# Sixteen-head attention: six bfloat16 part products on 99 rows become three float32r part products on two row halves

**Trace summary.** The page is one execution under the profiler, slowest core; times in us unless marked ns, Lnnn a source line. Parts: engine busy times, 40 slices in busy tenths (PEclk is TensorE's granted clock), DMA queues, the critical chain, the costliest instruction groups (busy, mean ns, idle before and its releaser), DMA issues. The chain is left out here.

```text
span 3438.2 us, 61170 instructions
## 1 busy us (share of the span) xinstructions
PE 3287.8 (96%) x21500; PEld 1950.4 (57%) x21500; DVE 2488.4 (72%) x5515; ACT 1598.3 (46%) x2880; POOL 461.0 (13%) x538
## 2 busy tenths in 40 slices
PE   9988999999999999769979999969999999999999
PEld 5652222222222222458854444548898898888988
DVE  5556989898989888340026565478888888888885
ACT  5534888888888888412214344322222222222221
POOL 0022111111111101030015242200000000000000
PEclk9986999999999999879989999979999999999999
DMA  7686667576666661232112221130000000000000
GB/s 279 243 242 87 103 98 108 96 108 99 103 102 102 94 81 30 74 139 94 37 59 68 78 82 63 44 131 12 13 10 11 13 11 13 10 11 13 11 13 7
DMA packets 148301, 257.27 MB, mean 75 GB/s; under 512 B 23848, under 2 KB 99472, under 8 KB 147536
## 3 DMA queue, kind: packets, MB, share of 16 engines
q1 hardware_dynamic: 132752, 218.29, 30.0%
q0 software_dynamic: 10288, 31.21, 2.7%
q10 hardware_dynamic: 5008, 5.00, 0.5%
HBM read 170.38 MB, written 83.64 MB: 74 GB/s over the span
## 5 line engine op out<-in xcount | busy, mean ns | idle before, releaser
L725 DVE TENSOR_REDUCE at_pmax<-at_psm 128x2 f32<-128x1024 f32 (+1 forms) x832 | 944.6, 1178 | 135.5 <-PE at_psm L553 130.7
L662 ACT ACTIVATE ring<-at_pss 128x512 f32<-128x512 f32 (+1 forms) x1664 | 895.2, 595 | 207.7 <-PE at_pss L577 204.4
L577 PE MATMUL at_pss<-at_qs,at_ks 99*128 99x512 bf16 (+1 forms) x1664 | 513.8, 388 | 18.4 <-issue 11.2
L1892 PE MATMUL mt_psd<-mt_xl,mt_key_in 128*128 128x128 f32 x4096 | 491.5, 279 | 4.6 <-DMA mt_key_out<-m_out 4.6
L1892 PEld LDWEIGHTS mt_psd<-mt_xl,mt_key_in 128*128 128x128 f32 x4096 | 470.0, 193 | 6.0 <-DMA mt_key_out<-m_out 4.7
L1918 PE MATMUL mt_psu<-mt_key_out,mt_g 128*128 128x256 f32 x2048 | 447.4, 379 | 1.3 <-DVE mt_g L2130 1.3
L585 PE MATMUL at_pso<-ring,at_vw 128*32 128x512 f32 (+1 forms) x3328 | 445.5, 607 | 0.0
L1918 PEld LDWEIGHTS mt_psu<-mt_key_out,mt_g 128*128 128x128 f32 x2048 | 386.7, 190 | 52.6 <-DVE mt_g L2130 1.4
L577 PEld LDWEIGHTS at_pss<-at_qs,at_ks 99*128 99x128 bf16 (+1 forms) x1664 | 116.4, 98 | 495.8 <-ACT ring L662 429.2
L1980 ACT ACTIVATE mt_g<-mt_psd 128x512 f32<-128x512 f32 x256 | 152.8, 597 | 354.0 <-PE mt_psd L1892 353.6
L551 PE MATMUL at_psm<-at_ks,at_qs 64*128 64x512 bf16 (+1 forms) x1024 | 272.2, 344 | 11.3 <-DVE at_pmax L725 10.0
(11 more groups left out here) (240 smaller groups left out, 4204.2 us busy)
## 6 DMA issues: line engine op xcount, KB each, us to landing
at_ks<-k_dram SPq DMA_DIRECT2D x192, 200.1 KB, 6.7
k_dram<-pj_kp SPq DMA_DIRECT2D x24, 800.5 KB, 5.4
xs_dram<-at_qf POOLq DMA_DIRECT2D x68, 256.0 KB, 3.2
v_dram<-pj_v SPq DMA_DIRECT2D x8, 1664.0 KB, 6.6
at_vd<-v_dram SPq DMA_DIRECT2D x32, 416.0 KB, 10.5
wide_ctxT<-ctxT SPq DMA_DIRECT2D x8, 1601.0 KB, 7.0
at_kh<-k_dram SPq DMA_DIRECT2D x124, 100.1 KB, 5.6
at_qs<-q_dram SPq DMA_DIRECT2D x192, 64.0 KB, 6.8
```

The costliest lines, as they stand in the source:

```text
L577: nc.tensor.matmul(ps_s[0:r, score_slot(u, n), :], ks[:, g, j, kt * P:kt * P + r], qs[:, g, j, :], start=True, stop=True).then_inc(s_mm, 1)
L662: nc.scalar.activation(pr[0:r, (NST * g + n) % PRING, :], ps_s[0:r, score_slot(u, n), :], ACT.Exp, scale=SCALE).then_inc(expd, 1)
L725: nc.vector.tensor_reduce(heads, found, AX.X, ALU.max).then_inc(m_red, 1)
L1892: ins = nc.tensor.matmul(ps_d[:, j % 2, y * P:y * P + P], key_in[:, k, j * YB + y, :], xl[:, s, k, :], start=k == 0, stop=k == KC - 1)
```

**Old kernel.**

| | us |
|---|---|
| median of 3 runs | 3437.7 (3435.01 to 3442.34) |
| profiled execution, span of core 0 | 3438.2, mean granted clock 0.970 |
| TensorE busy | 3287.8 (96%) |
| VectorE busy | 2488.4 (72%) |
| ScalarE busy | 1598.3 (46%) |
| GpSimd busy | 461.0 (13%) |

**Task.**

```
# x: 8 x 512 x 256, ctx: 8 x 1601 x 256, 16 heads of 16
q = heads(layernorm(x) @ Wq.T)          # 8, 512, 16, 16
k = heads(ctx @ Wk.T)                   # 8, 1601, 16, 16
v = heads(ctx @ Wv.T)
energy = einsum('nqhd,nkhd->nhqk', q, k)
attn = softmax(energy / 16, axis=3)     # over the 1601 keys
out = einsum('nhql,nlhd->nqhd', attn, v)
x = x + tanh(g_xattn[0]) * (out @ Wo.T + bo)
# then: routed experts, one wide-head attention, a product-key memory (not changed)
```

**Change tried.** q and k are split into two float32r parts instead of three bfloat16 parts (one rounding, one subtraction) and stored as 4-byte values. Three part products are stacked (3 x 16 = 48 rows) with two rows for the maximum. Even heads have their stack on rows 0 to 49, odd heads on rows 64 to 113; scores and maxima read the same tiles, and the separate copy for the maxima is gone. The last span of keys is 66 wide instead of 65. In a step, one maxima pair stands behind the second score and one behind the fourth. The constant rows are set for whole blocks of rows, and the first load of the third product waits for that. The maximum is split in two parts and goes out in four transfers instead of three.

```diff
-        parts = {"k": st.sb("kp", [P, PB, 3, KC, KEYS], BF16), "q": st.sb("qp", [P, PB, 3, KC, S], BF16)}
+        parts = {"k": st.sb("kp", [P, PB, 2, KC, KEYS], F32R), "q": st.sb("qp", [P, PB, 2, KC, S], F32R)}
...
                     for c in range(NKC):
-                        part1(c)
-                        if c:
-                            part2(c - 1)
-                    part2(NKC - 1)
+                        high_part(c)
...
                     for c in range(NKC):
-                        subtract1(c)
-                        if c:
-                            subtract2(c - 1)
-                    subtract2(NKC - 1)
+                        low_part(c)
...
-Q_PART = [0, 1, 0, 1, 2, 0]
-K_PART = [0, 0, 1, 1, 0, 2]
+Q_PART = [0, 1, 0]
+K_PART = [0, 0, 1]
 TERMS = DH * len(Q_PART)
-STACK = TERMS + 3
-MAX_PARTS = 4
-MAX_ROWS = DH * MAX_PARTS
+STACK = TERMS + 2
+HALF = P // 2
...
-        ks, qs = st.sb("ks", [STACK, SLOTS, HG, KEYS], BF16), st.sb("qs", [STACK, SLOTS, HG, S], BF16)
-        kh, qh = st.sb("kh", [P, SLOTS, HG // 2, KEYS], BF16), st.sb("qh", [P, SLOTS, HG // 2, S], BF16)
+        ks, qs = st.sb("ks", [P, SLOTS, HG // 2, KEYS], F32R), st.sb("qs", [P, SLOTS, HG // 2, S], F32R)
...
+        def heads_in(eng, b, g, n, h):
+
+            rows = slice(g * HG * DH, (g + 1) * HG * DH)
+            eng.dma_start(ks[operand_rows(n, h), g, :, :].bitcast(F32), t["k_dram"][b, K_PART[n], rows].rearrange("(p j d) n -> d p j n", j=2, d=DH)
+                          [:, :, h, :]).then_inc(kq_in[g], 16)
+            eng.dma_start(qs[operand_rows(n, h), g, :, :].bitcast(F32), t["q_dram"][b, Q_PART[n], rows].rearrange("(p j d) n -> d p j n", j=2, d=DH)
+                          [:, :, h, :]).then_inc(kq_in[g], 16)
+
+        def first_heads_in(eng, g, halves_of):
+
+            for n in range(len(Q_PART)):
+                if n == len(Q_PART) - 1:
+                    eng.wait_ge(ones, 2 * g + 2)
+                for h in halves_of:
+                    heads_in(eng, 0, g, n, h)
...
-                        nc.tensor.matmul(ps_m[:, n % MBANKS, 0, to:to + w], qs[0:MAX_ROWS, g, 2 * p, q * P:q * P + P],
-                                         ks[0:MAX_ROWS, g, 2 * p, a:a + w], start=True, stop=True)
-                        ins = nc.tensor.matmul(ps_m[:, n % MBANKS, 1, to:to + w],
-                                               qh[MAX_ROWS:2 * MAX_ROWS, g, p, q * P:q * P + P],
-                                               kh[MAX_ROWS:2 * MAX_ROWS, g, p, a:a + w], start=True, stop=True)
+                        for h in range(2):
+                            rows = slice(h * HALF, h * HALF + TERMS)
+                            ins = nc.tensor.matmul(ps_m[:, n % MBANKS, h, to:to + w], qs[rows, g, p, q * P:q * P + P],
+                                                   ks[rows, g, p, a:a + w], start=True, stop=True)
...
-                    nc.tensor.matmul(ps_s[0:r, score_slot(u, n), :], ks[:, g, j, kt * P:kt * P + r], qs[:, g, j, :],
+                    rows = slice(j % 2 * HALF, j % 2 * HALF + STACK)
+                    nc.tensor.matmul(ps_s[0:r, score_slot(u, n), :], ks[rows, g, j // 2, kt * P:kt * P + r], qs[rows, g, j // 2, :],
                                      start=True, stop=True).then_inc(s_mm, 1)
...
                         for j in range(HG):
                             if j == BETWEEN:
-                                maxima(kt)
+                                maxima(kt, 0)
                             if kt < KT:
                                 scores(u, g, kt * HG + j)
...
+                        maxima(kt, 1)
...
+                for s in range(SLOTS):
+                    for h in range(2):
+                        nc.gpsimd.memset(ks[h * HALF + 2 * DH:(h + 1) * HALF, s, :, :].bitcast(F32), 1.0).then_inc(ones, 1)
+                        pool.wait_ge(ones, 2 * s + h + 1)
                 nc.gpsimd.memset(vw[:, :, :, :], 1.0).then_inc(v_ones, 1)
...
                     me.then(nc.gpsimd.tensor_copy(mpart[:, 0, :], mfull[:, :]))
-                    me.then(nc.gpsimd.tensor_tensor(mrest[:, :], mfull[:, :], mpart[:, 0, :], ALU.subtract))
-                    me.then(nc.gpsimd.tensor_copy(mpart[:, 1, :], mrest[:, :]))
-                    nc.gpsimd.tensor_tensor(mpart[:, 2, :], mrest[:, :], mpart[:, 1, :], ALU.subtract).then_inc(m_parts, 1)
+                    nc.gpsimd.tensor_tensor(mpart[:, 1, :], mfull[:, :], mpart[:, 0, :], ALU.subtract).then_inc(m_parts, 1)
```

More of the change, by code:

```diff
@@ L14 @@
 F32 = mybir.dt.float32
+F32R = mybir.dt.float32r
 BF16 = mybir.dt.bfloat16
@@ L113, in project @@
         w = {n: st.sb(n, [P, KC, D]) for n in ("wq", "wk", "wv")}
-        xn = st.sb("xn", [P, PB, QT, D])
-        xnT = st.sb("xnT", [P, PB, KC, S])
-        parts = {"k": st.sb("kp", [P, PB, 3, KC, KEYS], BF16), "q": st.sb("qp", [P, PB, 3, KC, S], BF16)}
+        xn = st.sb("xn", [P, QT, D])
+        xnT = st.sb("xnT", [P, KC, S])
+        parts = {"k": st.sb("kp", [P, PB, 2, KC, KEYS], F32R), "q": st.sb("qp", [P, PB, 2, KC, S], F32R)}
         v = st.sb("v", [P, PB, G, KT, HG * DH])
-        rest = st.sb("rest", [P, RING, 512])
         stats, mv = st.sb("stats", [P, QT, 6]), st.sb("mv", [P, QT, 2])
@@ L126, in project @@
         turned, xnT_ready = sem("pj_turned"), sem("pj_xnT")
-        mm, first, left, second, third = (sem(f"pj_{n}") for n in ("mm", "part1", "rest", "part2", "part3"))
+        mm, high, low = (sem(f"pj_{n}") for n in ("mm", "high", "low"))
         v_mm, v_out, stored = sem("pj_v_mm"), sem("pj_v_out"), [sem("pj_stored0"), sem("pj_stored1")]
         v_clear = sem("pj_v_clear")
-        NSTORE = 3 + 3 + 1
+        NSTORE = 2 + 2 + 1
         def out_of(parts_of, s, part, m, a, n):
@@ L163, in parts_out @@
                     def parts_out(n):
-                        for part in range(3):
+                        for part in range(2):
                             sp.dma_start(t[n + "_dram"][b, part].rearrange("(m p) n -> p m n", p=P),
-                                         parts[n][:, s, part, :, :]).then_inc(stored[s], 16)
-                    sp.wait_ge(third, b * NCH + NKC)
+                                         parts[n][:, s, part, :, :].bitcast(F32)).then_inc(stored[s], 16)
+                    sp.wait_ge(low, RING + b * NCH + NKC)
                     parts_out("k")
@@ L176, in step @@
                         sp.dma_start(ctx[:, s, :, :], t["ctxT_in"][b + PB]).then_inc(ctx_in[s], 16)
-                    sp.wait_ge(third, (b + 1) * NCH)
+                    sp.wait_ge(low, RING + (b + 1) * NCH)
                     parts_out("q")
@@ L205, in step @@
                             pe.wait_ge(ctx_in[s], i * 16 + 16)
-                        pe.wait_ge(left, b * NCH + c + 1)
+                        pe.wait_ge(low, b * NCH + c + 1)
                         for k in range(KC):
@@ L217, in step @@
                             ins = nc.tensor.transpose(ps_t[:, k, q * P:q * P + P],
-                                                      xn[:, s, q, k * P:k * P + P], t["ident"][:, :])
+                                                      xn[:, q, k * P:k * P + P], t["ident"][:, :])
                     ins.then_inc(turned, 1)
@@ L231, in step @@
                     for c, (what, m, a, n) in list(enumerate(chunks))[NKC:]:
-                        pe.wait_ge(left, b * NCH + c + 1)
+                        pe.wait_ge(low, b * NCH + c + 1)
                         for k in range(KC):
                             ins = nc.tensor.matmul(ps_c[:, (NCH * s + c) % RING, 0:n], w["wq"][:, k, m * P:m * P + P],
-                                                   xnT[:, s, k, :], start=k == 0, stop=k == KC - 1)
+                                                   xnT[:, k, :], start=k == 0, stop=k == KC - 1)
                         ins.then_inc(mm, 1)
@@ L254, in step, with high_part @@
                 def step(b, i, s, ahead):
-                    def part1(c):
+                    def high_part(c):
                         what, m, a, n = chunks[c]
@@ L258, in part1 @@
                         nc.scalar.activation(out_of(what, s, 0, m, a, n), ps_c[:, (NCH * s + c) % RING, 0:n],
[L259 to L265, removed]
+                                             ACT.Copy).then_inc(high, 1)
                     act.wait_ge(stored[s], i * 16 * NSTORE + 1)
                     for c in range(NKC):
-                        part1(c)
-                        if c:
-                            part2(c - 1)
-                    part2(NKC - 1)
+                        high_part(c)
                     for kt in range(KT):
@@ L294, in _, with norms @@
                 nc.vector.memset(v[:, :, :, KT - 1, :], 0.0).then_inc(v_clear, 1)
-                dve.sem_inc(left, RING)
+                dve.sem_inc(low, RING)
                 dve.sem_inc(xnT_ready, 1)
                 dve.wait_ge(x_first, 16)
-                def norms(b, s):
```

(104 more changed lines are left out.)

**Outcome.** The kernel now needs 15.6% more time.

The median after is 3979.7 us (3952.9 to 3981.4, 4 runs) against 3438.8 us before; the ratio is 1.1557, 95% interval 1.1523 to 1.1591. The forecast was 3340 us. The profiled execution has a span of 3979.4 us and a mean granted clock of 0.822, where it was 0.970 before.

The account below looks back on a forecast made before the run. The prediction took VectorE to bound the attention and TensorE's saving of about 183 us to exceed VectorE's 130.3 us idle; three quarters of that idle time, 98 us, off 3438.8 us gave 3340 us, range 3300 to 3405.

Parts of the forecast that it names:

- the clock: TensorE in the attention: the prediction names no clock and gives no size for a change of it.
- VectorE is nearest its limit, so TensorE's saving becomes VectorE's gain: Attention: VectorE busy 177.49 of 200 us; a quicker TensorE can give back at most its 130.3 us idle.
- the forecast 98 us: Attention: three quarters of VectorE's 130.3 us idle before the reductions of the maxima, taken as won.
- The second maxima pair, moved behind the fourth score, lets scores pass: Attention step: scores no longer queue behind a pair waiting 0.22 us for VectorE; no separate gain given.
- Two scores on separate halves run together, a pair in 0.39 us: Attention scores: 0.39 instead of 0.61 us a pair, two pairs in 416 steps, about 183 us of TensorE's time.
- It ends slower only if float32r products don't run together, at 3620 us: Attention: maxima pairs cost 0.61 instead of 0.39 us, scores gain nothing, 183 us added; chance of slower 0.21.
- Nothing counted for projections and loads: Projections lose a rounding and a subtraction, loads move fewer bytes, stores a third more; counted as nothing.

**Why the prediction was wrong.**

**The main cause is the granted clock of TensorE.** From 400 to 1800 us of the kernel after it is 0.64 on average, so about 72% of that time at 1.2 GHz and the rest at 2.4 (1 - 0.72/2 = 0.64); the kernel before stood at 1.00 from 400 to 1400 us. Busy time and clock (the last column but two) of the kernel before and then of the kernel after:

```profile
400.00:1400.00 1000.00, 988.65 (x6306) 234.03 (x6305) 870.25 (x842) 820.81 (x1553) 149.24 (x238) 1.00 0.60 92
```

```profile
400.00:1800.00 1400.00, 1359.27 (x5962) 495.48 (x5958) 868.81 (x809) 758.09 (x1456) 126.33 (x176) 0.64 0.34 55
```

A step (one key tile of a unit, 403 of them between the first and the last copy of a unit's sums) takes 4.56 us at the low level and 2.91 us at the high one, 3.99 us on average, against 2.67 us before. By these durations the low clock costs about 403 x (3.99 - 2.91) = 435 us, and the step that is longer even at the full clock 403 x (2.91 - 2.67) = 97 us (estimates), of 541 us lost. A run agrees: with the first maxima pair of each step computed twice, in the same order and type and with the same overlap, the clock is 1.00 and the time 3548 us, 431 us less than the 3980 us of the change. That kernel differs by added matmuls alone. With every score computed twice the clock is 1.00 too, and the time is 3726 us.

**The step that failed first is a term that the prediction puts at nothing without a reason: the clock.** All its prices are durations at the full clock, and it counts TensorE's saved time as a gain without asking whether the clock stays. It fell to 0.64, and that cost about 435 us. The busy share gives no hint of it: TensorE is 96% busy before and after.

**What makes the clock fall is shown in part.** The new order and float32r are both needed in the changed kernel. The order put into the kernel before alone kept the clock at 1.00 and cost 55 us; all of the change but the order (both maxima pairs again between the second and the third score) took 3472.5 us at 0.98, and all of the change with bfloat16 in place of float32r took 3459.5 us at 0.97. More matmuls in each step bring the clock back. That the overlap of scores has a part is not shown: with both scores of a pair read from the same rows, which undoes it, the clock was 0.50 throughout and the time 4306 us. The smaller stack (50 rows in place of 99) is in all of these variants but the one with the order alone, and its part was not tested.

Idle time of TensorE is not the explanation by itself. In 10 us of the kernel after, nearly all at the full clock and up to the next fall, its waits were (us in total, times, longest us), in the view of waits from 1006 to 1016 us:

```profile
PE at_pss L552 <- ACT ring L635: 0.8, 3, 0.3
```

The windows of 4 us around it show the level (the last column but two: the clock):

```profile
1000.00:1004.00 4.00, 4.00 (x17) 1.70 (x9) 0.81 (x3) 1.61 (x4) 0.88 (x3) 0.50 0.01 4
1004.00:1008.00 4.00, 3.72 (x17) 1.04 (x16) 2.98 (x3) 1.95 (x5) 2.00 (x3) 0.72 0.60 202
1008.00:1012.00 4.00, 3.73 (x27) 1.07 (x28) 3.60 (x4) 2.88 (x6) 0.00 (x0) 1.00 0.14 32
1012.00:1016.00 4.00, 3.47 (x21) 1.29 (x21) 3.10 (x4) 3.07 (x7) 0.87 (x1) 1.00 0.00 0
1016.00:1020.00 4.00, 3.87 (x16) 1.32 (x16) 2.01 (x2) 1.81 (x5) 0.00 (x0) 0.56 1.08 155
1020.00:1024.00 4.00, 4.00 (x18) 1.21 (x16) 2.45 (x2) 1.87 (x4) 0.00 (x0) 0.50 0.96 113
```

The clock falls after steps with such gaps and then stays down while TensorE looks fully busy, 4.00 of 4.00 us. But with bfloat16 parts TensorE waited 112.9 us from 400 to 1400 us, up to 0.7 us at a time, and the clock was 0.97. The two kernels with added matmuls filled the waits as they added work, so which of the two brought the clock back stays open. The Trainium skill, "TensorE: Matmul & The Clock Gate", section "A second HAM failure mode: psum-queue depth-cycling", tells of a kernel whose small idle times between groups of matmuls made the clock swing between its two levels. The trace of the kernel after agrees in that the clock goes between 0.50 and 1.00 with waits of 0.3 us in the high stretch shown; the bfloat16 kernel had more such waits and kept 0.97.

**"VectorE is nearest its limit, so TensorE's saving becomes VectorE's gain": wrong, also near the full clock.** The kernel with float32r and overlap in the old order keeps its clock at 0.98, and VectorE's idle time before the reductions is 140.1 us there, against 130.3 us before; nothing of the forecast 98 us came:

```profile
L698 DVE TENSOR_REDUCE at_pmax<-at_psm 128x2 f32<-128x1024 f32 x768 | 899.5, 1219 | 140.1 <-PE at_psm L528 134.7
```

What sets the step, as read from the trace, is a loop through ScalarE. With three banks for scores, the fourth score waits for the exponential of the step's first; the values stand behind the fourth score, and the next step's first score behind the values. Read from one step of that kernel at the full clock: 0.60 us from the first score to its exponential, 0.65 us to the fourth score's weight load, 0.43 us to the values, 0.99 us of values, 2.67 us in all. By this reading overlap shortens what fits beside the loop, but hardly the loop; no run took the loop away, with a fourth bank for instance.

**"The second maxima pair, moved behind the fourth score, lets scores pass": wrong in sign.** There the pair stands between that score and the values, on that loop. The order alone cost the kernel before 55 us (3492.7 us), and a step of the kernel after at the full clock takes 2.91 us, against 2.67 us in the old order.

**"Two scores on separate halves run together, a pair in 0.39 us": right, but the price was too low.** At the full clock a pair takes 0.50 us in float32r instead of 0.61 us; bfloat16 reaches the forecast 0.39 us. So the saving per pair is 0.11 us and not 0.22 us, and by the reading above it isn't on the path.

**"It ends slower only if float32r products don't run together, at 3620 us": the wrong mechanism.** They run together; the loss came mainly from the clock, and its 541 us are three times the 183 us that this rival added.

**Nothing counted for projections and loads: nearly right.** The first copy of a unit's sums starts 12.5 us later, 2% of the loss; with the first maxima pair computed twice, which changes nothing in projections and loads, it starts 0.6 us later than before.

**What to carry to other kernels.**

Before work is taken from TensorE, look for what else holds the length of its step: if it is a loop through another engine, the saving may win nothing. Read the granted clock of the stage before and after, as a fall can cost more than the saving was worth. A step should be judged by its closed loop (which bank frees which matmul), not by the engine with the highest busy share, and nothing should be put between the last score and the values if that is the loop. To test whether a slow stage is a matter of clock, compute something twice beside the loop: if the kernel gets faster, it is.

**What the runs showed of the hardware that was not expected.**

- A TensorE that the profile shows as busy for 1800.00 of 1800 us had a clock of 0.50 all the while (both scores of a pair on rows 0 to 49, 4306 us), and one that waited 112.9 us in 1000 us kept 0.97 (bfloat16 parts). The Trainium skill, "TensorE: Matmul & The Clock Gate", section "What's actually happening", says that the clock is set by how busy the engine has lately been. In these two runs the busy time of the profile does not tell the level; what does was not separated here.
- Added matmuls can make a kernel faster: with the first maxima pair of each step computed twice the clock went from 0.64 to 1.00 and the time from 3980 to 3548 us.
- Once low, the clock can stay low for tens of us: in the kernel after it was 0.50 from 1020 to 1060 us with TensorE shown busy for all 40 us, while in the kernel with the old order no fall between 400 and 1400 us lasted more than about 8 us (0.98 on average).
- float32r matmuls of 512 columns run on two row halves at once (0.50 us for a pair of scores, 0.39 us in bfloat16), and two weight loads take 0.19 us instead of 0.10 us in bfloat16.
